# One comparison per eight tiles and four PSUM banks in the plain edge passes of a graph network

### What is the reference?

```python
msg = h[src] * coef
out = jax.ops.segment_sum(msg, dst, num_segments=n)
```

### What was edited?

The numbers 0 to 127 are copied into a PSUM bank once per pass, in a block of its own. The eight comparisons of a unit become one, which reads the numbers from PSUM and the ranks from SBUF, both broadcast to eight tiles. The sums use banks 0 to 3 in place of 0 to 7, so that a unit takes the banks of the unit two before it, and TensorE waits for that unit's copies.

```diff
         rank4 = sb(name + "_rank", [TE, 4, UT], at=buf)
+        numbers = bank(7)[:, 0:TE]
+        with nc.Block() as block:
+            @block.vector
+            def _(dve):
+                nc.vector.tensor_copy(numbers, iota_run[:, :])
...
                     dve.wait_ge(dve_chain.sem, dve_chain.at(n + 1))
-                    for t in range(UT):
-                        ins = nc.vector.tensor_scalar(onehot[:, v, t, 0:TE - 1], iota_run[:, 0:TE - 1], rank4[:, v, t:t + 1],
-                                                      None, ALU.is_equal)
-                    ins.then_inc(onehot_ready[0].sem, 1)
+                    nc.vector.tensor_tensor(onehot[:, v, :, 0:TE - 1],
+                                            numbers[:, 0:TE - 1].unsqueeze(1).to_broadcast([TE, UT, TE - 1]),
+                                            rank4[:, v, :].unsqueeze(2).to_broadcast([TE, UT, TE - 1]), ALU.is_equal
+                                            ).then_inc(onehot_ready[0].sem, 1)
...
-                    wait(pe, evacuated[0], 2 * n - 6)
+                    wait(pe, evacuated[0], 2 * n - 2)
                     for t in range(UT):
-                        ins = nc.tensor.matmul(bank(2 * v + t // 4)[:, (t % 4) * F:(t % 4 + 1) * F], onehot[:, v, t, :],
+                        ins = nc.tensor.matmul(bank(2 * (v % 2) + t // 4)[:, (t % 4) * F:(t % 4 + 1) * F], onehot[:, v, t, :],
                                                got[:, v, t, :], start=True, stop=True)
...
                             nc.scalar.activation(sums[:, s, first:first + 4, :].rearrange("p t f -> p (t f)"),
-                                                 bank(2 * v + q), ACT.Copy).then_inc(evacuated[0].sem, 1)
+                                                 bank(2 * (v % 2) + q), ACT.Copy).then_inc(evacuated[0].sem, 1)
```

### What did one profiled run look like?

How to read it: one execution, slowest core, us unless ns; L and a number is a source line. 1 busy time by engine, 2 the same in 40 slices (tenths; PEclk the granted TensorE clock), 3 DMA queues, 4 the chain that set the end, 5 groups by cost and what they waited for, 6 DMA issues and landing times. The chain is left out here.

```text
span 12697.9 us, 136986 instructions
## 1 busy us (share of the span) xinstructions
PE 5686.6 (45%) x30504; PEld 4514.1 (36%) x30504; DVE 4685.5 (37%) x15678; ACT 2931.9 (23%) x5386; POOL 9107.1 (72%) x8591
## 2 busy tenths in 40 slices
PE   0233333333369999984333333333333333333333
PEld 0223323323245555554333333333333323333332
DVE  5233333333266666654222221222222333333335
ACT  4111111111155444542111111111111111222223
POOL 3588888888727777766777776777777657777773
PEclk6666666666689999996555555655555556666665
DMA  4555555555554444444333334333333433333333
GB/s 147 101 71 73 71 71 73 70 72 73 88 156 136 131 133 134 134 123 124 105 105 102 105 105 117 97 105 105 103 104 105 131 68 117 117 117 117 115 115 85
DMA packets 1286698, 1339.77 MB, mean 106 GB/s; under 512 B 406491, under 2 KB 1119105, under 8 KB 1236432
## 3 DMA queue, kind: packets, MB, share of 16 engines
q0 software_dynamic: 451072, 575.97, 23.9%
q1 hardware_dynamic: 688288, 693.49, 16.9%
q10 hardware_dynamic: 147248, 69.27, 2.2%
HBM read 711.82 MB, written 626.20 MB: 105 GB/s over the span
## 5 line engine op out<-in xcount | busy, mean ns | idle before, releaser
L1230 POOL DMA_INDIRECT E_got<-table,E_idx x3136 | 2983.0, 951 | 1023.9 <-issue 955.1
L1498 POOL DMA_INDIRECT acc<-to_add,idx_buf x1568 | 2442.1, 1557 | 498.9 <-issue 256.3
L1265 PE MATMUL ps<-E_got,E_onehot 128*128 128x128 f32 x6272 | 1462.7, 427 | 2502.3 <-DMA E_got<-table,E_idx 2502.3
L1265 PEld LDWEIGHTS ps<-E_got,E_onehot 128*128 128x128 f32 x6272 | 1357.6, 328 | 2607.5 <-issue 2607.5
L1678 POOL DMA_INDIRECT m_got<-table,idx x1568 | 1480.6, 944 | 737.4 <-issue 473.6
L2017 POOL DMA_INDIRECT a_got<-table,a_idx x1568 | 1482.8, 946 | 534.1 <-issue 477.5
L1287 ACT ACTIVATE E_sums<-ps 128x512 f32<-128x512 f32 x784 | 468.1, 597 | 3505.7 <-PE ps L1265 3505.7
L1241 DVE COPY E_idx<-src_T 128x8 int32 (+1 forms) x392 | 92.0, 235 | 3022.6 <-PE ps L1265 3015.3
L1433 PE MATMUL ps<-same,s_onehot 128*128 128x128 bf16 x1568 | 224.3, 293 | 1377.6 <-ACT counts L1462 1377.6
L2104 PE MATMUL ps<-a_msg,a_onehot 128*128 128x136 f32 x3136 | 640.8, 382 | 353.8 <-DVE a_msg L2069 300.1
L1462 ACT ACTIVATE counts<-ps 128x512 f32<-128x512 f32 x392 | 233.9, 597 | 2272.9 <-DMA acc<-to_add,idx_buf 2070.4
(11 more groups left out here) (375 smaller groups left out, 10678.7 us busy)
## 6 DMA issues: line engine op xcount, KB each, us to landing
runs<-E_sums SPq DMA_DIRECT2D x196, 1024.0 KB
runs<-a_sums SPq DMA_DIRECT2D x98, 1088.0 KB
runs<-m_sums SPq DMA_DIRECT2D x98, 1024.0 KB
rows_in<-by_run ACTq DMA_DIRECT2D x800, 64.0 KB
rows_in<-by_run SPq DMA_DIRECT2D x784, 64.0 KB
E_got<-table,E_idx POOLq DMA_INDIRECT x3136
ea<-edge_attr SPq DMA_DIRECT2D x97, 512.0 KB
L_parts<-acc SPq DMA_DIRECT2D x56, 462.0 KB
```

The costliest lines, as they stand in the source:

```text
L1230: nc.gpsimd.indirect_dma_start(got[:, v, t, :], None, tab_in, bass.IndirectOffsetOnAxis(ap=idx4[:, v, t:t + 1], axis=0)).then_inc(gathered ...
L1265: ins = nc.tensor.matmul(bank(2 * v + t // 4)[:, (t % 4) * F:(t % 4 + 1) * F], onehot[:, v, t, :], got[:, v, t, :], start=True, stop=True)
L1498: nc.gpsimd.indirect_dma_start(acc[k], bass.IndirectOffsetOnAxis(ap=idx_buf[:, s, t:t + 1], axis=0), to_add[:, s, t, :], None, compute_op= ...
```

### How fast was the old version?

| what | before |
|---|---|
| median of 3 runs (lowest to highest) | 12694.37 us (12691.76 to 12695.27) |
| the profiled execution's own time | 12699.65 us |
| its span in the trace | 12697.9 us |
| POOL busy in the span | 9107.1 us (72%) |
| PE busy | 5686.6 us (45%) |
| DVE busy | 4685.5 us (37%) |
| ACT busy | 2931.9 us (23%) |
| granted TensorE clock, mean | 0.671 |
| gathers of the plain edge passes, first and last start | 5892.3 and 10021.0 us |

### Faster or slower?

The edit hardly moved the run time (-0.17%).

| what | before | after |
|---|---|---|
| median of 22 runs each (lowest to highest) | 12694.21 us (12688.52 to 12702.2) | 12674.07 us (12666.72 to 12677.49) |
| ratio to the kernel before, 95% interval | | 0.9983 (0.9977 to 0.999) |
| the profiled execution's own time | 12699.65 us | 12672.57 us |
| its span | 12697.9 us | 12670.8 us |
| granted TensorE clock, mean | 0.671 | 0.671 |

A forecast was written before the change was run, and what follows sets the result against it. The prediction took GpSimd's gathers in the two plain edge passes to set the pace. It summed 12694 - 22 (gathers left alone) + 3 (added blocks) = 12675 us, 8 times in 10 between 12664 and 12699 us.

The forecast's parts named there:

- GpSimd sets the pace, VectorE and TensorE have slack: Plain edge passes: GpSimd's 3136 gathers, 951 ns each, set the pace; TensorE's 2502.3 us idle all waits for gathered rows.
- The forecast of 1.4 us for the long comparison: Plain edge passes: one comparison over 1016 columns was to take some 1.4 us instead of 1.71 us, off the path.
- A gather that starts in a comparison is lengthened, and reading PSUM ends that: 22 us off: Plain edge passes: one gather in eight takes 1.01 us, not 0.94; numbers in PSUM would take 22 us off.
- The estimate from the means: Plain edge passes: mean gather 951 ns falling to the message pass's 944 ns, 7 ns x 3136 = 22 us off.
- the one from a single gather: Plain edge passes: the single stretched gather seen, 0.07 us x 392 = 27 us off, given beside the 22 us.
- One added block per pass, a few us together: Each plain edge pass: a small copy and a meeting of the engines, unpriced by any row; 3 us in the sum.
- The way to the slower side: Plain edge passes: the long comparison holds up a gather for 1.4 us per unit, adding some 550 us; slower chance 0.07.
- one row against it: Message pass: a gather beside an instruction that reads PSUM keeps 0.94 us, set against the 550 us hold-up.
- the start of a new group of eight: Plain edge passes: other possible cause of the stretched gather; then nothing comes off and the time is about 12697 us.

### Why was the prediction right?

**The cause.** The time came down because comparisons against numbers in SBUF held up nearly one gather in eight (363 of 3136), and comparisons against numbers in PSUM hold up none. Gathers were the pace of both passes: the 3136 of them fell from 951 to 944 ns on average, 23.0 us of busy time, and the kernel from 12694.21 to 12674.07 us. Three kernels show that it is the place of the numbers. One long comparison with the numbers left in SBUF made the kernel 268 us slower than it was before the change, with gathers of 1036 ns. Eight short ones with the numbers in PSUM gave the gain in full (0.9983 of the time before, as the whole change). Four banks without the rest gave nothing (0.9999).

**GpSimd sets the pace, VectorE and TensorE have slack.** This held. VectorE's share of the passes could go up (eight comparisons from PSUM take 2.15 us a unit in place of 1.71) or down (one takes 1.22 us) at the same gain. The forecast of 1.4 us for the long comparison, taken from 0.69 us for 512 columns in proportion, was high, because 512 columns at 0.69 us and 1016 at 1.22 us do not lie on a line through zero; nothing hung on it.

**A gather that starts in a comparison is lengthened, and reading PSUM ends that: 22 us off.** The size held, and the mechanism in the main. It is not every such gather: 737 started while VectorE compared and 363 were lengthened. One that starts 0.2 to 0.3 us in is almost never lengthened; there VectorE gives way, for the fifth of the eight comparisons takes 0.42 us (median) in such units and 0.28 us in the others. The estimate from the means (7 ns x 3136 = 22 us) came nearer to the timed 20 us than the one from a single gather (0.07 us x 392 = 27 us), which took every unit of eight tiles to have its lengthened gather and rounded its length up: 363 gathers were 0.065 us longer, 24 us in all.

**One added block per pass, a few us together.** The sign was right and the size too large: 0.6 us for each block, 1.2 us for the two, against 3 us put into the sum. The forecast of 12675 us lies 1 us from the median, which is closer than either term was known, so that is luck; 23.0 - 1.2 us would give 12672 us.

**The way to the slower side.** One unbroken comparison does keep a gather out until it ends, but only with the numbers in SBUF. It was priced at 550 us from 1.4 us in each unit; the kernel that took that way, with one comparison from SBUF, lost 268 us, 0.7 us in each of 392 units. A gather begins 0.2 to 0.6 us into the comparison, which lasts 1.22 us, and waits only for the rest.

The forecast set one row against it: in the message pass, a gather that kept its 0.94 us beside an instruction that reads PSUM and SBUF. It came out right, but that row could not decide, and this was luck. The gather began 0.02 us after the instruction, and in the same trace a gather that began 0.02 us into an instruction on two SBUF tensors kept its 0.94 us as well:

```profile
7979.16 1.14 DVE L827 TENSOR_TENSOR L2a_agg<-L2a_agg,L2a_in 128x896 f32<-128x896 f32 x1 [1.41 <-DMA L2a_agg<-runs,node_row]
7979.18 0.94 POOL L748 DMA_INDIRECT L2a_agg<-runs,node_row  x1 [0.30 <-issue]
```

Later starters tell the two apart, and the trace before had them. Beside the same instruction of the message pass, 59 gathers began more than 0.1 us in, and none took over 0.953 us. One of them, 0.43 us in:

```profile
5655.58 0.69 DVE L1790 TENSOR_TENSOR m_got<-m_got,ps 128x512 f32<-128x512 f32 x1 [1.52 <-PE ps L1698]
5656.01 0.95 POOL L1678 DMA_INDIRECT m_got<-table,idx  x1 [0.31 <-issue]
```

**What the forecast could not say** was whether the lengthened gather came from the comparisons or from the start of a new group of eight. The traces settle it: the length goes away while the groups remain, and a held gather ends some 0.82 us after the VectorE instruction that held it. In the kernel before, the gather that began at 6502.78 us ended at 6502.78 + 1.01 = 6503.79, which is 0.82 us after 6502.97, the end of the last comparison; that is so, within 0.02 us, for 339 of the 363. With one comparison from SBUF, a gather that began 0.27 us in ended at 6517.90 us, again 0.82 us after the comparison's end at 6517.08.

The Trainium skill, page "SBUF — State Buffer", section "Who interferes with whom", says that VectorE and GpSimd share one pair of SBUF ports as an exclusive lock, that a VectorE instruction with two SBUF inputs contends there with a GpSimd instruction that reads SBUF, and that one with at most one SBUF input outside the two-port modes does not. The traces agree: a gather begun 0.27 us into a comparison with two SBUF inputs took 1.77 us, and one begun 0.27 us into the same comparison with one input in PSUM 0.94 us. By the same section tensor_scalar from SBUF can enter a two-port mode and take the pair; the 1.01 us gather before the change is what that would look like, but no run here shows which mode the eight comparisons ran in.

### What carries over to other kernels?

Where GpSimd's gathers set the pace, look for the gathers that start well inside a VectorE instruction: their length against those that start outside is the price, and it can be read before anything is built. Moving one operand of that instruction to PSUM took the price away here, at 0.6 us for each setting-up block and a PSUM bank. Fewer, longer VectorE instructions are not safe beside gathers by themselves: with both operands in SBUF, joining eight into one turned a loss of 0.06 us a unit (23.0 us in 392 units) into one of 0.7 us.

### What did the runs show of the hardware that was not expected?

The hold is not special to the comparisons. In the node pass between the two edge passes of the kernel after, which the change does not touch, the timeline has every case (start us, length us, engine, line, operation):

```profile
7931.61 1.09 DVE L842 TENSOR_TENSOR L2a_tab<-ps,dinv 128x896 f32<-128x896 f32 x1 [4.56 <-PE ps L775]
7932.06 0.94 POOL L748 DMA_INDIRECT L2a_agg<-runs,node_row  x1 [0.30 <-issue]
...
8005.29 1.09 DVE L842 TENSOR_TENSOR L2a_tab<-ps,dinv 128x896 f32<-128x896 f32 x1 [4.84 <-PE ps L775]
8005.33 0.94 POOL L748 DMA_INDIRECT L2a_agg<-runs,node_row  x1 [0.30 <-issue]
...
8007.81 1.14 DVE L827 TENSOR_TENSOR L2a_agg<-L2a_agg,L2a_in 128x896 f32<-128x896 f32 x1 [1.43 <-DMA L2a_agg<-runs,node_row]
8007.83 0.94 POOL L748 DMA_INDIRECT L2a_agg<-runs,node_row  x1 [0.30 <-issue]
8008.98 1.09 DVE L828 TENSOR_TENSOR L2a_agg<-L2a_agg,dinv 128x896 f32<-128x896 f32 x1
8009.07 1.82 POOL L748 DMA_INDIRECT L2a_agg<-runs,node_row  x1 [0.30 <-issue]
```

Beside an instruction with one input in PSUM (the first two pairs) the gather takes 0.94 us, whether it starts 0.45 or 0.04 us in. One that starts 0.09 us into an instruction on two SBUF tensors (the last pair) takes 1.82 us and ends at 8010.89, again 0.82 us after VectorE's end at 8010.07. One that starts only 0.02 us after such an instruction (the third pair) keeps 0.94 us, while VectorE's takes 1.14 us in place of 1.09. This is no single case: in this pass five gathers began within 0.03 us of the start of an instruction on two SBUF tensors, all five kept 0.94 to 0.95 us, and the five instructions took 1.12 to 1.15 us; three that began within 0.04 us of one that reads PSUM left it at 1.09 us. So either side can be the one that waits, by which of them comes first. That it is a port for which they wait is not shown by these rows.
